# ScalarE normalises x in the first stage, and the routing to experts is worked out once for all tiles

## The edit

ScalarE instead of VectorE normalises x, as rstd * x + (-mean * rstd); VectorE makes the small factor -mean * rstd. The expert scores of all 32 tiles are kept, and the one-hot routing of all tiles is worked out by five VectorE operations after the last step, where before each group had its own ten.

```diff
--- before.py
+++ after.py
@@ -217,10 +217,12 @@
         moments = sb("moments", [P, GT, 2])
         std = sb("std", [P, GT])
         rstd = sb("rstd", [P, GT])
-        gate = sb("gate", [P, GT, T])
-        gmax = sb("gmax", [P, GT])
-        ranked = sb("ranked", [P, GT, T])
-        first = sb("first", [P, GT])
+        mean_part = sb("mean_part", [P, GT])
+        gate = sb("gate", [P, TILES, T])
+        gmax = sb("gmax", [P, TILES])
+        highest = sb("highest", [P, TILES, T])
+        ranked = sb("ranked", [P, TILES, T])
+        first = sb("first", [P, TILES])
         qk_sb = [sb(f"qk_sb{i}", [P, GROUP]) for i in range(2)]
         qcos = [sb(f"qcos{i}", [P, GROUP]) for i in range(2)]
         qsin = [sb(f"qsin{i}", [P, GROUP]) for i in range(2)]
@@ -256,6 +258,7 @@
         moments_done = sem("moments_done")
         std_done = sem("std_done")
         rstd_done = sem("rstd_done")
+        mean_done = sem("mean_done")
         xn_done = sem("xn_done")
         xt_mm = sem("xt_mm")
         xt_done = sem("xt_done")
@@ -394,6 +397,18 @@
                 act.wait_ge(moments_done, group(i, s) + 1)
                 nc.scalar.activation(std[:], moments[:, :, 1], ACT.Sqrt, bias=eps_col[:]).then_inc(std_done, 1)
 
+            def normalise_x(i, s):
+                G, g = group(i, s), s // MB % 2
+                act.wait_ge(mean_done, G + 1)
+                if later(G, 2):
+
+                    act.wait_ge(xt_mm, G - 1)
+                    act.wait_ge(xn_out[g], (i + s // BODY) * 16)
+                for t in range(GT):
+                    last = nc.scalar.activation(xn_sb[g][:, t, :], x_sb[g][:, t, :], ACT.Identity, bias=mean_part[:, t:t + 1],
+                                                scale=rstd[:, t:t + 1])
+                last.then_inc(xn_done, 1)
+
             def copy_xt(i, s):
                 G, g = group(i, s), s // MB % 2
                 act.wait_ge(xt_mm, G + 1)
@@ -443,6 +458,8 @@
                     fold_hi(i, s - 3)
                 if s % MB == 0 and group_exists(i, s + MB):
                     std_dev(i, s + MB)
+                if s % MB == 1 and group_exists(i, s + MB):
+                    normalise_x(i, s + MB)
 
             def squares():
                 act.wait_ge(bias_in, 32)
@@ -451,6 +468,7 @@
                 nc.scalar.activation(w_sq[:], wqk_sb[:], ACT.Square).then_inc(squares_done, 1)
 
             std_dev(0, 0)
+            normalise_x(0, 0)
             squares()
             copy_xt(0, 0)
             act.wait_ge(scale_step, 18)
@@ -562,41 +580,35 @@
             def norm_rest(i, s):
                 G, g = group(i, s), s // MB % 2
                 dve.wait_ge(std_done, G + 1)
+                if later(G, 1):
+
+                    dve.wait_ge(xn_done, G)
                 nc.vector.reciprocal(rstd[:], std[:]).then_inc(rstd_done, 1)
                 dve.wait_ge(rstd_done, G + 1)
-                if later(G, 2):
-
-                    dve.wait_ge(xt_mm, G - 1)
-                    dve.wait_ge(xn_out[g], (i + s // BODY) * 16)
-                for t in range(GT):
-                    last = nc.vector.tensor_scalar(xn_sb[g][:, t, :], x_sb[g][:, t, :], moments[:, t, 0:1],
-                                                   rstd[:, t:t + 1], ALU.subtract, ALU.mult)
-                last.then_inc(xn_done, 1)
+                nc.vector.scalar_tensor_tensor(mean_part[:], moments[:, :, 0], -1.0, rstd[:], ALU.mult, ALU.mult).then_inc(mean_done, 1)
 
             def take_v(i, s):
-                n, t = i * BODY + s, s % GT
+                n = i * BODY + s
                 dve.wait_ge(v_mm, n + 1)
                 nc.vector.tensor_tensor(v_sb[:, bass.ds(n, 1), :].rearrange("p a d -> p (a d)"), v_ps[s % 2][:, 0:D],
                                         bv_row[:], ALU.add)
-                nc.vector.tensor_copy(gate[:, t, :], v_ps[s % 2][:, D:VN]).then_inc(v_done, 1)
-
-            def route(i, s):
-
-                G = group(i, s)
-                dve.wait_ge(v_done, (G + 1) * GT + 2)
+                nc.vector.tensor_copy(gate[:, n, :], v_ps[s % 2][:, D:VN]).then_inc(v_done, 1)
+
+            def route():
+
+                ranks = rank_row[:].unsqueeze(1).broadcast_to([P, TILES, T])
+                dve.wait_ge(v_done, TILES + 2)
                 nc.vector.tensor_reduce(gmax[:], gate[:], AX_X, ALU.max).then_inc(gate_step, 1)
-                dve.wait_ge(gate_step, G * 4 + 1)
-                for t in range(GT):
-                    last = nc.vector.scalar_tensor_tensor(ranked[:, t, :], gate[:, t, :], gmax[:, t:t + 1], rank_row[:],
-                                                          ALU.is_equal, ALU.mult)
-                last.then_inc(gate_step, 1)
-                dve.wait_ge(gate_step, G * 4 + 2)
+                dve.wait_ge(gate_step, 1)
+                nc.vector.tensor_tensor(highest[:], gate[:], gmax[:].unsqueeze(2).broadcast_to([P, TILES, T]),
+                                        ALU.is_equal).then_inc(gate_step, 1)
+                dve.wait_ge(gate_step, 2)
+                nc.vector.tensor_tensor(ranked[:], highest[:], ranks, ALU.mult).then_inc(gate_step, 1)
+                dve.wait_ge(gate_step, 3)
                 nc.vector.tensor_reduce(first[:], ranked[:], AX_X, ALU.max).then_inc(gate_step, 1)
-                dve.wait_ge(gate_step, G * 4 + 3)
-                for t in range(GT):
-                    last = nc.vector.tensor_scalar(onehot[:, bass.ds(G * GT + t, 1), :].rearrange("p a e -> p (a e)"),
-                                                   rank_row[:], first[:, t:t + 1], None, ALU.is_equal)
-                last.then_inc(gate_step, 1)
+                dve.wait_ge(gate_step, 4)
+                nc.vector.tensor_tensor(onehot[:, 0:TILES, :], ranks, first[:].unsqueeze(2).broadcast_to([P, TILES, T]),
+                                        ALU.is_equal)
 
             def rope_sum(i, s):
                 n, G = i * BODY + s, group(i, s)
@@ -620,8 +632,6 @@
             def step(i, s):
                 if s % MB == 0 and group_exists(i, s + MB):
                     norm(i, s + MB)
-                if s % MB == 1 and exists(i, s - MB):
-                    route(i, s - MB)
                 if exists(i, s - 1):
                     take_v(i, s - 1)
                     rope_sum(i, s - 1)
@@ -691,6 +701,7 @@
                 scale_chain(n)
             dve.wait_ge(tables_in, 32)
             bodies(dve, step)
+            route()
             for r in range(EARLY * QC):
 
                 qt, j = divmod(r, QC)
```

## The computation

```python
def _layernorm(x, axis=-1, eps=1e-05):
    m = jnp.mean(x, axis=axis, keepdims=True)
    v = jnp.var(x, axis=axis, keepdims=True)
    return (x - m) / jnp.sqrt(v + eps)
...
def _L0_ffn_ref(x, tile_sigs, W, b):
    scores = jnp.einsum('bsd,td->bst', x, jnp.sign(tile_sigs))
    idx = jnp.argmax(scores, axis=-1)
    all_out = jnp.einsum('bsd,tde->bste', x, W) + b[None, None]
    out = jnp.take_along_axis(all_out, idx[:, :, None, None], axis=2)
    return out[:, :, 0, :]
x = L0_attn_x
xn = _layernorm(x, axis=-1)
x = x + _L0_attn_ref(xn, L0_attn_w_qkv, L0_attn_b_qkv, L0_attn_w_out, L0_attn_b_out) + _L0_ffn_ref(xn, L0_ffn_tile_sigs, L0_ffn_W, L0_ffn_b)
```

## Where the time went without the edit

| | before |
|---|---|
| time, median of 3 | 1610.61 us (1610.22 to 1611.57) |
| time of the profiled execution | 1608.61 us |
| its span | 1606.8 us |
| TensorE busy | 1484.2 us (92%) |
| VectorE busy | 1315.7 us (82%) |
| ScalarE busy | 1280.7 us (80%) |
| GpSimd busy | 335.0 us (21%) |

### Its profile

One profiled execution on the slowest core, in us unless ns is written; L12 is line 12 of the kernel. 1 busy time (PEld: TensorE's weight loads), 2 busy tenths in 40 slices (PEclk: granted clock), 3 DMA queues, 4 the chain that ended last, 5 costly groups with the idle time before them and its releaser, 6 DMA issues. The chain is left out here.

```text
span 1606.8 us, 41101 instructions
## 1 busy us (share of the span) xinstructions
PE 1484.2 (92%) x13303; PEld 498.5 (31%) x13303; DVE 1315.7 (82%) x2882; ACT 1280.7 (80%) x1606; POOL 335.0 (21%) x445
## 2 busy tenths in 40 slices
PE   6787899999999899998999899989999999999999
PEld 4444312222322223222222222222222232223227
DVE  6898789899888788887888788878887888888606
ACT  3232229999989888997899788988898889989985
POOL 5566305420011001100110011001110011002506
PEclk9898759999999999999999999999999999999999
DMA  6333400221122112211221122111120122111206
GB/s 224 106 127 100 133 19 2 55 60 45 27 49 58 37 41 57 57 41 42 56 57 41 42 57 57 41 42 38 46 59 20 35 56 57 27 33 35 80 1 209
DMA packets 67647, 95.17 MB, mean 59 GB/s; under 512 B 17989, under 2 KB 52437, under 8 KB 67170
## 3 DMA queue, kind: packets, MB, share of 16 engines
q1 hardware_dynamic: 52384, 59.01, 13.8%
q0 software_dynamic: 10512, 29.44, 7.1%
q10 hardware_dynamic: 4530, 3.90, 0.8%
HBM read 67.74 MB, written 24.15 MB: 57 GB/s over the span
## 5 line engine op out<-in xcount | busy, mean ns | idle before, releaser
L1121 ACT ACTIVATE probs<-st_ps 128x1024 f32<-128x1024 f32 x1024 | 1019.4, 1036 | 44.8 <-PE st_ps L1362 31.4
L1148 DVE TENSOR_REDUCE chunk_max<-wide_ps 128x1 f32<-128x512 f32 x1276 | 849.5, 687 | 179.3 <-PE wide_ps L1349 172.2
L1377 PE MATMUL o_ps<-probs,vh 128*32 128x256 f32 x8192 | 661.0, 395 | 33.3 <-issue 18.2
L1362 PE MATMUL st_ps<-q_st,k_st 51*128 51x512 f16 x2048 | 641.4, 385 | 0.0
L1349 PE MATMUL wide_ps<-k_st,q_st 48*128 48x512 f16 x1276 | 467.4, 394 | 7.4 <-DVE chunk_max L1148 2.3
L1090 ACT ACTIVATE apart_abs<-wide_ps 128x512 f32<-128x512 f32 x384 | 232.2, 605 | 134.7 <-PE wide_ps L1349 111.1
L1349 PE MATMUL wide_ps<-f_st,q_st 48*128 48x512 f16 x768 | 302.0, 395 | 14.7 <-DVE chunk_max L1148 12.9
L1377 PEld LDWEIGHTS o_ps<-probs,vh 128*32 128x32 f32 x8192 | 162.0, 108 | 380.3 <-issue 312.9
L1154 DVE CUSTOM_DVE_ANT_0 fold_sum<-wide_ps,apart_abs 128x512 bf16<-128x512 f32 x384 | 261.2, 680 | 3.2 <-PE wide_ps L1349 3.2
L1349 PEld LDWEIGHTS wide_ps<-k_st,q_st 48*128 48x128 f16 x1276 | 116.2, 93 | 324.6 <-issue 196.9
L1028 POOL COPY vh<-v_sb 128x256 f32 (+1 forms) x32 | 12.5, 397 | 918.7 <-ACT o_acc L1107 915.5
(11 more groups left out here) (146 smaller groups left out, 936.1 us busy)
## 6 DMA issues: line engine op xcount, KB each, us to landing
q_st<-qk_parts SPq DMA_DIRECT2D x192, 64.0 KB
k_st<-qk_parts SPq DMA_DIRECT2D x192, 64.0 KB
qk_parts<-parts SPq DMA_DIRECT2D x16, 512.0 KB, 2.9
ffn_sorted<-y_tile SPq DMA_DIRECT2D x40, 128.0 KB, 4.2
xn<-xn_sb SPq DMA_DIRECT2D x8, 512.0 KB, 3.5
xc_sb<-in_L_attn_x_dram SPq DMA_DIRECT2D x32, 128.0 KB, 2.7
out_dram<-y_sb SPq DMA_DIRECT2D x32, 128.0 KB, 2.5
x_sb<-in_L_attn_x_dram ACTq DMA_DIRECT2D x6, 512.0 KB, 3.8
```

The lines of the kernel that those rows point to most:

```text
L1121: nc.scalar.activation(probs[kt % P_BUFS][:, half * (L // 2):(half + 1) * (L // 2)], st_ps[half][:], ACT.Exp, scale=scale).then_inc(exp_do ...
L1148: nc.vector.tensor_reduce(maxima[:, qt, j:j + 1], wide_ps[k % WIDE][:], AX_X, ALU.max).then_inc(wide_read, 1)
L1362: mm = nc.tensor.matmul(st_ps[half][:, c * 512:(c + 1) * 512], k_st[u][HALF:HALF + RA, kt * P:(kt + 1) * P], q_st[u][HALF:HALF + RA, j * 5 ...
L1377: last = nc.tensor.matmul(o_ps[VW * c:VW * (c + 1), half * OQ:(half + 1) * OQ], vh[u][:, kt, :], probs[kt % P_BUFS][:, q:q + OQ], start=(k ...
```

## Timing with the edit

Faster: a run takes 2.3% less time than it did.

| | before | after |
|---|---|---|
| time, median of 4 | 1611.09 us (1610.22 to 1612.79) | 1574.48 us (1572.19 to 1575.42) |
| ratio after to before | | 0.9769 (95% interval 0.9752 to 0.9786) |
| span of the profiled execution | 1606.8 us | 1570.3 us |

Nearly all of it comes from the first stage: the first exponential of attention starts at 202.6 us instead of 238.2 us, 35.6 of the 36.5 us by which the two spans differ.

The account below looks back on a forecast made before the run. TensorE's own work was taken to pace the first stage, except where transposes wait for normalised x. Of that 28.1 us, 7.5 us was kept back, leaving about 20.6 us: 1610.6 to 1590 us, range 1582 to 1600.

Parts of the forecast that it names:

- both moves: First stage: removing the two costliest routing groups, 19.7 and 15.7 us, and moving 3.27 us of normalising per group to ScalarE.
- the transposes' wait for x: First stage, each group of four tiles: TensorE's wait for normalised x, 28.1 us over six groups, most of which should go.
- VectorE's queue as what made x late: First stage: VectorE's queue holds the routing ahead of the rope products and of the normalisation, so x comes late.
- 1.6 to 2.3 us for ScalarE's four operations: Normalising per group on ScalarE, starting about 2 us earlier than VectorE's did; x should be ready before the last projection ends.
- the projection's bias behind them on ScalarE would not be missed: First stage: the last projection's bias, held up on ScalarE by the normalising, is needed only after the transposes.
- The sum: Forecast gain: 28.1 us of TensorE's waiting for x less 7.5 us kept back, about 20.6 us.
- 7.5 us kept back for GpSimd: A quarter of the wait, 7 to 8 us: where keys are folded, GpSimd's queue then paces the rope sums.
- 20.6 us: Forecast gain of the whole kernel, from 1610.6 to 1590 us, as returned waiting of TensorE for x.
- small operations paid per tile: VectorE's two costliest routing groups in the first stage, 19.7 and 15.7 us, taken as mostly such operations.
- The five operations at the end: End of the first stage: routing over 256 columns comes back, 2 to 2.5 us, about what the last group's routing took.

## Looking back

### Why the prediction was wrong, though it named the right wait

**The main cause.** The 36.6 us come from moving the routing out of VectorE's queue, which let the normalised x arrive before TensorE needed it. With the routing alone moved, and x still normalised on VectorE, the kernel took 1575.98 us against 1610.74 us; with the normalisation alone on ScalarE, 1601.05 us; with both, 1574.48 us. The prediction credited both moves; the normalisation's brought 1.5 us on top of the routing's, which is within the spread of these runs. In the two traces of before and after, TensorE's wait for x ahead of its transposes fell from 28.1 to 0.9 us (27.2 us), and the four stretches from the transposes to the next projection behind a wait of about 6 us fell from 20.8 to 12.4 us together (8.4 us), since they ran at half the clock before. Together that is 35.6 of 36.6 us.

**What held.** The prediction named the transposes' wait for x as the place where the change acts, and VectorE's queue as what made x late. It estimated 1.6 to 2.3 us for ScalarE's four operations, and they took 2.07 us. That the projection's bias behind them on ScalarE would not be missed held in the group shown: it ended at 89.38 us, and the v projection and the head swap that follow the transposes came at their usual pace. Not foreseen was that ScalarE's copy of the transposed x then stands behind the bias and the casts: in three groups TensorE waited for it, 1.2 us in all, where it had not waited before.

**The step that failed: the wait was priced by its length alone.** The sum took 28.1 us of waiting and nothing that follows it. Behind each of the four waits of 5.8 to 6.2 us the granted clock stood at 0.50, 1.2 instead of 2.4 GHz, for the next 5.1 to 5.2 us, and eight transposes took 1.97 us instead of 1.04 us; behind the waits of 2.1 us it stood at 1.00. This was readable in the trace of before. That the idling causes it was shown by filling those four waits with spare matmuls: x came as late as before, yet the transposes took 1.09 us, and from the first transposes to the early search (the first products of q and k behind the last step) it took 138.2 instead of 146.9 us, 8.7 us less (the whole kernel went from 1610.74 to 1604.53 us). By the Trainium skill, *TensorE: Matmul & The Clock Gate*, section "What's actually happening", the clock gate has just these two levels and falls to the lower one when the engine has been idle; the traces agree as to the fall, with 0.50 and 1.00.

**The term that was mis-sized: 7.5 us kept back for GpSimd.** GpSimd did become full behind groups with folded keys, where it has extra work (busy for 28.8 of the 29 us from 34 to 63 us after the change, 20.4 us before), but it did not pace TensorE, which waited for x only twice, 0.44 and 0.46 us. So 27.2 us of the wait came back and not 20.6 us. The 6.6 us and the 8.4 us of the clock together are 15 of the 16 us by which the prediction fell short.

**Why the routing was so long.** The prediction took it for small operations paid per tile. Most of their time they were waiting for GpSimd. On eight columns one of them took 221 ns at the least and 1305 ns at the most, 618 ns in the median. The trace of before shows what they waited for:

```profile
38.90 0.76 DVE L590 SCALAR_TENSOR_TENSOR ranked<-gate,gmax,rank_row 128x8 f32<-128x8 f32 x1
38.92 0.72 POOL L517 TENSOR_TENSOR fold<-roped 128x256 f32<-128x256 f32 x1
39.60 0.73 POOL L518 TENSOR_TENSOR fold<-roped 128x256 f32<-128x256 f32 x1
...
39.91 0.44 DVE L597 TENSOR_SCALAR onehot<-rank_row,first 128x8 bf16<-128x8 f32 x1
```

Each of the two VectorE operations (DVE) ends 0.02 us after a GpSimd operation (POOL) that ran beside it. Of the 64 ranking and one-hot operations 34 took 0.43 us or more, and each of these ended in the same way, 0.02 to 0.03 us after one; the other 30 took 216 to 227 ns, none beside GpSimd for more than about 0.1 us. With the ranks read from PSUM the 28 ranking and 28 one-hot operations took 214 to 227 ns, 53 of them beside a GpSimd operation for over 0.15 us, and that alone brought the kernel from 1610.74 to 1587.16 us. By the Trainium skill, *SBUF — State Buffer*, section "Who interferes with whom", VectorE and GpSimd share a second pair of SBUF ports, an instruction of VectorE with two SBUF inputs, or in a mode that takes both ports, needs it, and whichever comes second blocks until the first has ended. The traces agree for the ranking operations, which have two input tensors in SBUF; the one-hot and the normalising operations have one and waited too, and no run shows in which mode they ran. This fits the waits of about 6 us in the groups right behind one with folded keys: there GpSimd has more to do, and the four ranking and four one-hot operations took 3.50 and 2.79 us in one such group, against 1.69 and 1.26 us in a group without. The four normalising operations on VectorE show it too: 1.38 us in all at the start, beside no GpSimd arithmetic, 4.10 us behind folded keys. Such waits did not vanish with the change: VectorE's rope sums, with both inputs in SBUF, took 1163 ns in the mean instead of 872 ns, but TensorE no longer waited long for what stands behind them.

**The end of the stage.** The five operations at the end were estimated at 2 to 2.5 us, about what the last group's routing took there. They took 3.15 us from 141.69 to 144.84 us, because the multiplication of the ranks, with both inputs in SBUF, took 1.34 us beside a GpSimd operation of 1.15 us, where its neighbour of the same 256 columns took 0.42 us. That is 0.8 us more than the last group's routing took before (2.38 us), and TensorE's wait in the early search behind it grew from 5.06 to 6.08 us.

### What to carry to other kernels

A wait of TensorE costs its length and, if it is long, also the stretch behind it at half clock: read the granted clock behind each long wait before summing. Where small VectorE operations vary several-fold in length beside a busy GpSimd, look whether each long one ends with a GpSimd operation; if so, do them once for all tiles (here 3.0 us in five operations in place of 38.3 us in eighty), or let them read a small constant operand from PSUM. Moving work to another engine helps little while what it needs still stands behind the same queue: here that part alone brought 9.7 us, and 1.5 us on top of the other, within the spread.

### What the runs showed of the hardware that was not expected

An operation on eight columns went from 677 ns in the mean to 218 ns by reading one of its two inputs from PSUM.

Waits of about the same length did not always have the same price. In the run with spare matmuls two waits of 2.21 us were left: behind one the eight transposes took 1.76 us and the way to the next projection 4.33 us, at a granted clock of 0.61, behind the other 1.07 and 2.7 us at 1.00.

The half clock did not always end once TensorE had work again. Before and after the change the granted clock fell to 0.50 during TensorE's wait in the early search and stayed there for over 60 us (180 to 244 us before, 145.5 to 208 us after), although TensorE was busy for 33.92 of the 34 us from 190 to 224 us before. This stretch is about as long in both kernels, so it is no part of the 36.6 us.
